# Adding the bias of keys and values in PSUM by a one-row product, and taking the relu of the keys from PSUM

## What was changed

A row of ones is made once on GpSimd. For each tile of keys and values, TensorE first multiplies that row by the row of biases into the bank (one row of contraction, 256 columns) and then accumulates the old product onto it. ScalarE takes the relu of the keys from PSUM; VectorE waits for that and copies the values from PSUM.

```diff
+        ones = sb("ones", [1, P])
-        k_pre = weighted[0]
...
                         for m, j in enumerate(tiles):
                             c = 1 + (j % CH) * P
-                            last = mm(at(name, g)[:, m * 256:(m + 1) * 256], xn1T[g][:, j // CH, c:c + P],
-                                      WT["WkvT"][:], start=True, stop=True)
+                            o = at(name, g)[:, m * 256:(m + 1) * 256]
+                            mm(o, ones[:], ROW["bkv"][0:1, :], start=True, stop=False)
+                            last = mm(o, xn1T[g][:, j // CH, c:c + P], WT["WkvT"][:], start=False, stop=True)
                         fills(last, g, name)
...
                 for g in both:
-                    for m in range(2):
-                        ready(act, i, g, "k_pre", m + 1, 2)
-                        af(k_tok[g][:, 2 * m:2 * m + 2, :], k_pre[g][:, 2 * m:2 * m + 2, :], ACT.Relu
+                    for m, name in enumerate(("kv_lo", "kv_hi")):
+                        full(act, i, g, name)
+                        ps = at(name, g)[:].rearrange("p (j n) -> p j n", n=2 * P)
+                        af(k_tok[g][:, 2 * m:2 * m + 2, :], ps[:, :, 0:P], ACT.Relu
                            ).then_inc(done["k_tok"][g], 1)
...
             def tail_kv(i, g):
                 for m, name in enumerate(("kv_lo", "kv_hi")):
-                    full(dve, i, g, name)
+                    ready(dve, i, g, "k_tok", m + 1, 2)
                     ps = at(name, g)[:].rearrange("p (j n) -> p j n", n=2 * P)
-                    js = slice(2 * m, 2 * m + 2)
-                    tt(k_pre[g][:, js, :], ps[:, :, 0:P],
-                       ROW["bkv"][:, 0:P].unsqueeze(1).to_broadcast([P, 2, P]), ALU.add
-                       ).then_inc(done["k_pre"][g], 1)
-                    drains(tt(v_tok[g][:, js, 0:P], ps[:, :, P:2 * P],
-                              ROW["bkv"][:, P:2 * P].unsqueeze(1).to_broadcast([P, 2, P]), ALU.add),
-                           g, name)
+                    drains(nc.vector.tensor_copy(v_tok[g][:, 2 * m:2 * m + 2, 0:P], ps[:, :, P:2 * P]), g, name)
...
-                last = nc.gpsimd.memset(v_tok[g][:], 1.0)
+                nc.gpsimd.memset(v_tok[g][:], 1.0)
+            last = nc.gpsimd.memset(ones[:], 1.0)
             last.then_inc(pool_set, 1)
```

More of the change, by code:

```diff
@@ L222, in build @@
         dve_passed = sem("dve_passed")
-        names = ["act_sq", "bias0", "cw", "gate0", "gate1", "kF_level", "k_pre", "k_tok", "ksq", "moe",
+        names = ["act_sq", "bias0", "cw", "gate0", "gate1", "kF_level", "k_tok", "ksq", "moe",
                  "mv0", "mv1", "mv2", "out", "probs", "ra", "r_head", "rF0", "rF_level", "rk", "rstd0",
```

## The computation

```python
k = (x @ Wk.T + bk).reshape(B, N, H, HD)
v = (x @ Wv.T + bv).reshape(B, N, H, HD)
k = jax.nn.relu(k)
kv = jnp.einsum('bnhd,bnhp->bhdp', k, v)
k_sum = k.sum(axis=1)
```

## Where the time went without the edit

| | |
|---|---|
| time, median of 3 runs | 758.99 us (757.48 to 762.58) |
| the profiled execution: span | 761.9 us |
| TensorE (PE) busy | 642.1 us, 84% |
| weight loads (PEld) busy | 545.5 us, 72% |
| VectorE (DVE) busy | 618.6 us, 81% |
| ScalarE (ACT) busy | 455.0 us, 60% |
| GpSimd (POOL) busy | 513.1 us, 67% |

### Its profile

The page is one execution under the profiler, slowest core; times in us unless marked ns, Lnnn a source line. Parts: engine busy times, 40 slices in busy tenths (PEclk is TensorE's granted clock), DMA queues, the critical chain, the costliest instruction groups (busy, mean ns, idle before and its releaser), DMA issues. The chain is left out here.

```text
span 761.9 us, 13966 instructions
## 1 busy us (share of the span) xinstructions
PE 642.1 (84%) x4198; PEld 545.5 (72%) x4198; DVE 618.6 (81%) x1580; ACT 455.0 (60%) x998; POOL 513.1 (67%) x519
## 2 busy tenths in 40 slices
PE   3799997888978888988989889798897888898780
PEld 2588777776877767977678777787697776788660
DVE  3689679995889868897799967999588986889667
ACT  5368673757557673675828667286664767465350
POOL 3658774976749746688567876587673974769613
PEclk9899999999989999899999999999999999989986
DMA  6000100002000010001000010000200001000000
GB/s 213 0 1 3 55 2 0 1 15 70 1 0 14 11 57 0 0 14 41 28 0 0 14 45 24 0 0 14 69 0 0 14 0 41 0 1 15 15 1 28
DMA packets 25946, 15.38 MB, mean 20 GB/s; under 512 B 832, under 2 KB 25408, under 8 KB 25792
## 3 DMA queue, kind: packets, MB, share of 16 engines
q1 hardware_dynamic: 25920, 15.06, 6.6%
HBM read 10.86 MB, written 4.19 MB: 20 GB/s over the span
## 5 line engine op out<-in xcount | busy, mean ns | idle before, releaser
L1096 POOL TENSOR_TENSOR moe<-moe,weighted 128x512 f32<-128x512 f32 x112 | 151.5, 1373 | 36.2 <-DVE weighted L795 35.7
L396 PE MATMUL bank_y<-late,act_sq 128*128 128x128 f32 x1024 | 128.9, 277 | 12.8 <-DVE weighted L795 8.4
L373 PE MATMUL bank_c<-rF,kF 128*128 128x128 f32 x896 | 121.9, 285 | 20.7 <-DVE rF L787 10.9
L373 PEld LDWEIGHTS bank_c<-rF,kF 128*128 128x128 f32 x896 | 114.3, 198 | 34.7 <-issue 31.2
L396 PEld LDWEIGHTS bank_y<-late,act_sq 128*128 128x128 f32 x1024 | 120.6, 192 | 21.1 <-DVE weighted L795 12.8
L573 ACT ACTIVATE u<-bank_h 128x512 f32<-128x512 f32 x128 | 76.7, 599 | 80.4 <-PE bank_h L389 80.4
L787 DVE TENSOR_TENSOR rF<-rF,tot 128x512 f32<-128x512 f32 x96 | 94.6, 986 | 7.8 <-PE bank_c L373 4.7
L773 DVE COPY_PREDICATED a_diag<-late,bank_c 128x512 f32<-128x512 uint32 x112 | 98.8, 882 | 0.0
L1084 POOL TENSOR_TENSOR kF<-kF,tot 128x256 f32<-128x256 f32 x96 | 71.4, 760 | 20.7 <-PE bank_c L373 20.6
L582 ACT ACTIVATE act_sq<-u 128x512 f32<-128x512 f32 x128 | 80.7, 631 | 4.1
L1055 POOL TENSOR_TENSOR rs<-ve,minus_half 128x4 f32<-128x4 f32 x32 | 38.7, 1210 | 61.3 <-DVE ve L755 61.3
(11 more groups left out here) (149 smaller groups left out, 1606.7 us busy)
## 6 DMA issues: line engine op xcount, KB each, us to landing
x_in<-x SPq DMA_DIRECT2D x16, 256.0 KB, 3.1
x_res<-x SPq DMA_DIRECT2D x16, 256.0 KB, 3.0
out<-o_out SPq DMA_DIRECT2D x16, 256.0 KB, 2.3
late<-in_late SPq DMA_DIRECT2D x1, 1192.0 KB, 8.4
vw<-in_w SPq DMA_DIRECT2D x1, 512.0 KB, 7.2
early<-in_early SPq DMA_DIRECT2D x1, 456.0 KB, 6.5
rows<-in_rows SPq DMA_DIRECT2D x1, 256.0 KB, 9.9
```

The lines of the kernel that those rows point to most:

```text
L373: last = mm(ps[:, j * P:(j + 1) * P], kF[g][:, j * P:(j + 1) * P], q, start=True, stop=True)
L396: last = mm(at(name, g)[:, j * P:(j + 1) * P], act_sq[g][:, j * P:(j + 1) * P], w2[:, e, :], start=True, stop=True)
L1096: tt(moe[g][:], moe[g][:], weighted[e % 2][g][:], ALU.add).then_inc(done["moe"][g], 1)
```

## Timing with the edit

Run time went up by 9.5%.

The change made the kernel slower by 9.5%: the ratio to the kernel before is 1.0953, with a 95% interval of 1.0902 to 1.1003. The median of five runs is 849.57 us (831.36 to 877.70), beside 762.58 us (757.48 to 764.89) for the kernel before in the same comparison. The runs of the changed kernel differ by how long TensorE had its lower clock (mean granted clock 0.925 in the run of 831.36 us, 0.870 in that of 877.70 us), and the ratio is taken from the two least disturbed of them (831.36 and 839.15 us).

What follows compares the result with a forecast made beforehand. TensorE was taken to set the pace where the change acts. Eight turns of 3.6 us make 29 us, cut to 23 us (3%) for time taken back and the last turn, with no VectorE credit: 782 us, range 767 to 790 us.

Steps and rivals of the forecast that it cites:

- A one-row product streams its columns as long as a full one: 3.6 us per turn.: On TensorE ahead of the router's products: eight added one-row products of 256 columns, 0.45 us each, cost 3.6 us per turn.
- What is late at VectorE's second diagonal fill stays late into the next turn.: Behind the second fill VectorE is dense, 5.65 of 6.00 us, so a delay there carries into the next turn.
- discount for the main part of the turn: No engine is always busy there, so some is taken back; with a last turn without router behind, 29 us become 23.
- I credit nothing of VectorE's saving.: Four VectorE additions fewer, 1.3 us per turn, lie ahead of the diagonal fill where VectorE idles, so count nothing.
- The strongest way to the other side: VectorE-bound main part swallows the extra products; VectorE's saving of 10.6 us shows: 748 us; chance 0.03 for over 1% faster.

## Afterwards

### Why the prediction was wrong

**The main cause.** The bias product has one row of contraction amid products of 128 rows, in the stage from the first product of keys and values to the router's first product. That costs twice. At each change of shape TensorE loads the weights with no product running: at full clock all 16 products of the stage start each 0.63 us instead of 0.43 us, which is 2.93 us more a turn than with 128 rows. With the bias contracted over 64 rows instead of one, where the changes of shape are the same and the clock stays full in the stage, the kernel took 794.81 us against 768.22 us with all 128 rows, 27 us more; about 23 us of that are the stage (8 times 2.93), and right behind it, in the router's stretch, the clock fell for a moment in five of the first seven turns (8.66 us instead of 6.99). And with a single row the granted clock falls from 2.4 to 1.2 GHz in the stage or just behind it, in each of the first seven turns, and products of the stage at the lower clock start each 1.15 us. This is the rest, from 4.5% over the kernel before (64 rows) to 9.5% (one row), about 38 us. The columns themselves, which were all that the prediction counted, cost 6.6 us (768.22 us, with 128 rows, against 761.60 us for the kernel before). The prediction had no term for a change of shape, and none for the clock.

**"A one-row product streams its columns as long as a full one: 3.6 us per turn."** This step failed. Where the bias product had the shape of its neighbours, the stage from the first product of keys and values to the router grew by 3.44 us (3.57 to 7.01), so the term was right for another kernel. With one row it grew by 6.37 us at full clock (to 9.94) and by 8.77 us in the mean (to 12.34), and the fall of the clock cost 3.11 us more a turn in the router's stretch behind it. The rows that the prediction read could not show it: every product in them had 128 rows. That the kernel with 128 rows, 768.22 us, lies within the predicted range of 767 to 790 us bears nothing out: it lies 14 us under the 782 us that the same columns were expected to cost.

The Trainium skill, "TensorEngine Tiling (Array Packing)", in its part "Tiling Modes" under "Key Properties", says that a change of the tiling mode drains TensorE. If the change between one or 64 rows and 128 is such a change of mode, which no row of the profile names, the trace agrees: the load of the next shape starts 0.33 us behind the last load, the pitch is 0.63 instead of 0.43 us, and 0.18 us is lost at each of the 16 switches (9.94 less 7.01, by 16).

**"What is late at VectorE's second diagonal fill stays late into the next turn."** The fill copies out of the bank that the router's products filled, and waits for the router's sigmoid; each of the two lanes has one. This step failed as well, the other way. With the bias contracted over 128 rows the second fill of the fourth turn came 3.44 us later (12.76 us after the first product of keys and values instead of 9.32: 372.44 to 385.20, 371.92 to 381.24), yet the mean turn took 90.46 us instead of 90.34. The lateness is given back in two places. First, VectorE's routing behind the fill is shorter when it comes later. In the kernel before, its timeline for VectorE and GpSimd reads:

```profile
382.87 1.04 POOL L1112 TENSOR_TENSOR rF<-rF,early 128x512 f32<-128x512 f32 x1
382.92 1.01 DVE L806 TENSOR_TENSOR den<-top 128x4 f32<-128x4 f32 x1
...
385.00 2.50 POOL L1125 TENSOR_TENSOR xnT_lo<-u,xnT_hi 128x512 fp32r<-128x512 f32 x2
385.12 1.21 DVE L813 TENSOR_TENSOR cw<-cw,den 128x32 f32<-128x32 f32 x1
```

and with the bias over 128 rows the same two operations, in another moment:

```profile
387.95 0.15 DVE L808 TENSOR_TENSOR den<-top 128x4 f32<-128x4 f32 x1
...
389.50 0.19 DVE L815 TENSOR_TENSOR cw<-cw,den 128x32 f32<-128x32 f32 x1
```

An addition of four elements per partition took 1.01 us while GpSimd ran a product over 512, and 0.15 us in the later moment; the addition ended at 383.93 us and GpSimd's product at 383.91. So VectorE seems to have waited behind GpSimd, though no run moves GpSimd's products alone. One operation went the other way: the copy of eight elements ahead of the addition took 0.17 us before and 1.23 us here, where it met another GpSimd product. In sum, from the second fill to the first use of the sums it took 9.18 us before (381.24 to 390.42) and 6.73 us here (385.20 to 391.93), so 2.45 us of the 3.44 came back. The Trainium skill, "SBUF — State Buffer", "Who interferes with whom", says that a VectorE instruction with two inputs in SBUF contends with a GpSimd instruction that reads SBUF; the trace agrees, with 1.21 us beside 0.19 us for one multiplication.

Second, TensorE waited for VectorE at the context products. Before, it stood 3.63 us there and went on at half clock (0.52 in the mean, 2.95 us for the rest of these products); with the bias over 128 rows it came later, waited half as long and kept its clock (1.00, 1.58 us for the rest). The same group of products in the two timelines:

```profile
395.45 1.23 PE L431 MATMUL bank_h<-kvm,qT 128*128 128x144 f32 x4 [3.63 <-DVE f L928]
```

```profile
397.22 0.76 PE L431 MATMUL bank_h<-kvm,qT 128*128 128x144 f32 x4 [1.81 <-DVE f L924]
```

By the next group of level products the two stood alike (26.48 and 26.36 us after the first product). So the stretch behind was bound by VectorE, whose routing in turn was held up beside GpSimd, and TensorE's dense stretch had some 3.4 us of slack a turn. Of the 4.9 us between the two profiled executions (766.8 and 761.9 us) 3.1 lie in the last turn, which has no routing behind the products (33.8 instead of 30.7 us from its first product to the end). The changed kernel used this slack up too: of the 11.88 us that a turn lost up to the value products, 3.84 came back, and 8.04 stayed. The prediction's discount for the main part of the turn, 6 us of 29, was far too small where the shape is kept: there 6.6 us were left.

**"I credit nothing of VectorE's saving."** Right. The new way out of PSUM alone, with no bias at all, took 761.46 us, a ratio of 1.0005 (0.9989 to 1.0022): four VectorE additions a turn fewer, all ahead of a wait for TensorE.

**The strongest way to the other side** (the main part of the turn swallows the extra products, and VectorE's saving shows, 748 us) did not come, as that saving lies ahead of a wait for TensorE. Its first half did: the main part of the turn does swallow the extra products where they keep the shape.

**What stays open.** Why the clock falls with one row and holds in the stage with 64: the runs show that it does, and that with four changes of shape a turn instead of 16 it still falls (in six of seven turns of the one run with a trace, the longest of four: 9.21 to 12.09 us instead of 7.57), but nothing between one and 64 rows was run. The clock's fall also differs from turn to turn and run to run, so the 38 us is a share of this comparison and not a constant.

### What to carry to other kernels

Having one row did not make the product cheap on TensorE here: its price was its columns, plus what it did to its neighbours. Give an added product the weight shape of the products around it (here a block of 1/128 against biases that lay in all partitions anyway: 768 us instead of 831 to 878). Grouping the odd shapes so that there are few changes helped less (792 us with four changes a turn), as the clock still fell. And before pricing an addition to a dense stretch, look at the first place behind it where that engine waits for another one: an addition smaller than that wait (3.44 us against 3.63 us here) may cost little (0.9% here).

### What the runs showed of the hardware that I had not expected

- A switch between weight tiles of 64 or one row and 128 rows cost 0.18 us each at full clock, on the products of both shapes (pitch 0.63 instead of 0.43 us for a product of 256 columns in two instructions).
- The granted clock fell from 2.4 to 1.2 GHz while TensorE went from product to product without any wait for another engine, one-row products in turn with full ones (0.66 in the mean over a stage of 14.34 us); with 64 rows and the same gaps it was 1.00 over that stage.
- VectorE operations of a few elements took up to 1.23 us beside GpSimd's products, and 0.15 to 0.19 us at other moments. The multiplication of the router's weights took 886 ns in the mean before and 192 ns in the changed kernel, the addition ahead of it 529 and 158 ns, a subtraction 433 and 161 ns: together 21 us less of VectorE's busy time over the kernel.
